# Softmax attention over a graph: when GpSimd waits for the landing of its gathers

## The chip, the cores and the metric

The kernel runs on one core of one Trainium2 chip. The metric is the device time of one execution in microseconds (us); a median over several runs is given where there are several. Engines are called TensorE (PE in the rows), VectorE (DVE), ScalarE (ACT), GpSimd (POOL) and SyncE (SP).

## The reference, cut to what matters

The network has four graph layers over 3125 nodes and 100,000 edges, each applied as `x = x + layer(relu(layer_norm(x)))`: an attention layer with clipped scores, two mean-aggregation layers (one block), a message layer with edge attributes, and a softmax-attention layer followed by a small dense block. Edges come sorted by destination. The change lies in the last one:

```python
h = (x @ W_att).reshape(n, H, D)                 # H = 8 heads, D = 64
src = jnp.concatenate([edge_index[0], loops])    # 100,000 edges and a loop per node
dst = jnp.concatenate([edge_index[1], loops])
e = a_src[src] + a_dst[dst]
e = jnp.where(e > 0, e, SLOPE * e)
m = jax.ops.segment_max(e, dst, num_segments=n)
e = jnp.exp(e - m[dst])
s = jax.ops.segment_sum(e, dst, num_segments=n)
alpha = e / (s[dst] + SM_EPS)
msg = alpha[:, :, None] * h[src]
out = jax.ops.segment_sum(msg, dst, num_segments=n)
```

## The kernel before, in words

The stages run one after the other: set-up and ordering, layer 0, the two mean-aggregation layers, the message layer (`tile_sum`, gathers at L1146), the tables of layer 3, the softmax-attention layer (`attend3`, L1620 to L1984) and the last stage (`finish_layer3`).

In `attend3` the edges are cut into 782 tiles of 128 edges (the last holds fewer). For each tile GpSimd issues one indirect DMA (L1735), a gather of 128 rows of 73 float32 values from `table3` in DRAM: the 64 features of the source node, a one, and its 8 source scores. Tile t lands in buffer t % 320 of `rows` (RING3 = 320). Eight tiles (U = 8) are a batch; all gathers of batch b raise the semaphore `rows_in[b % 12]` (RING = 12), and `landed(b)` names this semaphore and the value at which batch b is complete.

The tiles are worked on in parts of 64 (PART = 64), so there are 12 full parts and one of 14 tiles. For part p, `turn_far` on TensorE waits for the landing of every batch of the part and turns the source scores (L1893). VectorE then scores the part (`score`), finds the maxima per destination and settles them with those of the neighbours (`join`, `settle`, with small transposes on TensorE), ScalarE takes the exponential, and TensorE turns the weights back (`turn_att`).

The sums run in 981 steps of 128 edges against 16 destination nodes; four steps are a group, so a full part has 16 groups, and the last part runs the remaining 54. In each group g VectorE builds the weighted selection matrices (`build`, L1840), TensorE multiplies them with the gathered rows (`sums`, L1929) and raises `sums_ready`, and VectorE adds the result to the accumulator (`accumulate`, L1850). A step k takes the tile k - window, where window is the number of the block of 16 nodes, from 0 to 199; a tile is free for overwriting only when the steps have gone far enough for any window.

The three engines run the same order, written out by hand: in part p, after the group with index 4 (SCORED) the next part is turned and scored, after index 7 (JOINED) it is joined, after index 10 (SETTLED) it is settled. So `turn_far(p + 1)` stands in TensorE's order between the groups of index 4 and 5 of part p, and all that follows on TensorE and VectorE waits for it.

GpSimd's order is the list of gathers with two kinds of waits between them. From t = 320 on, every eighth gather first waits for `sums_ready` (the ring wait: the buffers must be free). And every sixteenth (REST x U) waits until the batch of eight just issued has landed (the landing wait). At t = 64 GpSimd also issues twelve small gathers (`tile_firsts`, L1724). After the last tile it waits for `top_written` and issues 32 more small gathers (L1740). Keys and node values come over SyncE's queue.

Of the kernel before, what the change touches and what calls it, by code (L numbers as in the profile page):

```python
# [32 lines left out]
U = 8  # L33
# [22 lines left out]
RING = 12  # L56
HOTS = 8
IN_ACC = 8
REST = 2
PACK = 16  # L60
BLK = 128
J = 16
# [1553 lines left out]
def part_tiles(p):  # L1616
    return min(PART, TILES - PART * p)


def attend3(nc, m):  # L1620
# [6 lines left out]
    with ExitStack() as stack:  # L1627
# [41 lines left out]
        def landed(b):  # L1669

            return rows_in[b % RING], base[b % RING] + 16 * U * (b // RING) + 16 * min(U, TILES - U * b)
# [47 lines left out]
        @block.gpsimd  # L1719
        def _(pool):  # L1720
            nc.gpsimd.memset(key_i[2][:, :], -1).then_inc(keys_blank, 1)
            def tile_firsts(p, landed):
                n = part_tiles(p)
                pool.indirect_dma_start(tile_first[0:n, p, :], None, m.node_values[:, :],  # L1724
                                        bass.IndirectOffsetOnAxis(ap=m.first_tile[0:n, p:p + 1], axis=0)).then_inc(landed, 16)
            tile_firsts(0, first_in)
            for t in range(TILES):
                if t == PART:
                    for p in range(1, NP):
                        tile_firsts(p, firsts_in)  # L1730
                if t >= RING3 and t % 8 == 0:
                    pool.wait_ge(sums_ready, (t + 7 - RING3 + NW - 1) // STEPS + 1)
                if t and t % (REST * U) == 0:
                    pool.wait_ge(*landed(t // U - 1))
                pool.indirect_dma_start(rows[:, t % RING3, :], None, m.table3[:, :],  # L1735
                                        bass.IndirectOffsetOnAxis(ap=m.tile_src[:, t:t + 1], axis=0)
                                        ).then_inc(rows_in[t // U % RING], 16)
            pool.wait_ge(top_written, 16 * NP)
            for c in range(2 * J):
                pool.indirect_dma_start(found[:, c // J, c % J, :], None, m.reference[:, :],  # L1740
                                        bass.IndirectOffsetOnAxis(ap=m.found_index[:, c // J, c % J:c % J + 1], axis=0)
                                        ).then_inc(found_in, 16)

        @block.vector
        def _(dve):
# [61 lines left out]
            def settle(p):  # L1807

                n = part_tiles(p)
                N_ = slice(0, n)  # L1810
                dve.wait_ge(back, p + 1)
                own(v.tensor_copy(first_last[N_, :, :], small_ps[N_, 4 * PART:4 * PART + 2 * H].rearrange("p (a h) -> p a h", a=2)))
                own(v.tensor_copy(ends[:, 0:1], ends[:, 2 * n:2 * n + 1]))
                if p:
                    _, values = nc.values_load_multi_w_load_instructions(
                        m.start_step[0:1, p - 1:p], engines=[mybir.EngineType.DVE], min_val=0, max_val=KJ - 1,
                        skip_runtime_bounds_check_because="a tile's last step is under KJ - 1")
                    own(v.scalar_tensor_tensor(factor[:, bass.ds(values[0], 1)], small_ps[:, 4 * PART + 2 * H:4 * PART + 2 * H + 1],
                                               m.mask3[:, p:p + 1], m.unmask3[:, p:p + 1], ALU.mult, ALU.add))
                for a, inside in enumerate((in_first, in_last)):  # L1820
                    own(v.tensor_tensor(near[N_, :, :], over(inside[N_, :].unsqueeze(1), (n, H, TILE)),
                                        over(first_last[N_, a, :].unsqueeze(2), (n, H, TILE)), ALU.add))
                    last = v.tensor_tensor(top[N_, :, :], near[N_, :, :], top[N_, :, :], ALU.max)
                    if a == 0:
                        own(last)
                last.then_inc(top_ready, 1)
                dve.wait_ge(top_ready, p + 1)
                v.tensor_tensor(z[N_, :, :], z[N_, :, :], top[N_, :, :], ALU.subtract).then_inc(z_ready, 1)
# [508 lines left out]
```

## Time and profile before

| | us |
|---|---|
| median of 3 runs (5500.31 to 5509.72) | 5507.14 |
| profiled execution, own time | 5506.94 |
| its span | 5505.2 |
| busy: PE / PEld / DVE | 3342.4 / 2166.6 / 3371.7 |
| busy: ACT / POOL | 2178.9 / 2221.2 |

The busy times are over the whole span. Each stage has other limits, so they say little about one of them. A row of a wait gives who waited, the line of the waiting instruction, and after the arrow what came last before it went on. A row of a timeline gives start, duration, engine, line, operation, how many instructions are merged, and in brackets the idle time of that engine just before. "Issue" in such a bracket is time in which the engine waited for nothing that the profile shows. PE is TensorE multiplying, PEld loading weights; the PE clock is the granted share of full speed (1.00 is 2.4 GHz). The chain of work that ended last, as the page has it, goes back only to about 5310 us, into the last stage, so it says nothing on the stage of the change; for that the waits and the timelines have to be read.

### The profile page before, as it was taken

Reading aid. Unit: us, or ns where it says so; the run is one execution under the profiler, and the core shown is the slowest. Engines: PE = TensorE matmul, PEld = TensorE weight load, DVE = VectorE, ACT = ScalarE, POOL = GpSimd, SP = SyncE. Lnnn points to the kernel's source line nnn. Section 1 sums busy time; section 2 is a strip of 40 time slices with the busy share of each in tenths; the row PEclk is TensorE's granted clock in tenths of the full one; section 3 lists DMA queues with packets and bytes.
Section 4 is the critical chain, followed back from the end, with each engine's and each line's share of the span. In section 5 each row is a group of like instructions: output and inputs, shape, how many; then the busy total and the mean of one; then the engine's idle time right before and its main releaser. Section 6 shows DMA issues by size and latency. Waiting matters only on the chain. (4 is left out here: it accounts for less than half of the span.)

```text
span 5505.2 us, 57846 instructions
## 1 busy us (share of the span) xinstructions
PE 3342.4 (61%) x14340; PEld 2166.6 (39%) x14340; DVE 3371.7 (61%) x5764; ACT 2178.9 (40%) x3989; POOL 2221.2 (40%) x2086
## 2 busy tenths in 40 slices
PE   5666669999999999978934433334213434343664
PEld 3555534444444444445623333333103333332652
DVE  5999989999999998931023211111325555554876
ACT  4999968788788787810000000000001102111300
POOL 0000013333333333300057777776477766666200
PEclk8999989999999999989955555555555555555556
DMA  2555554444444444478832242221211212121011
GB/s 69 162 162 163 163 146 111 119 117 112 112 115 117 109 115 108 104 155 180 185 61 49 50 97 50 50 51 22 35 31 33 39 31 38 32 38 31 7 43 32
DMA packets 546241, 474.27 MB, mean 86 GB/s; under 512 B 185773, under 2 KB 439736, under 8 KB 545085
## 3 DMA queue, kind: packets, MB, share of 16 engines
q1 hardware_dynamic: 493723, 416.13, 30.4%
q0 software_dynamic: 52288, 55.34, 6.1%
q8 instruction: 111, 1.82, 0.2%
q14 instruction: 119, 0.97, 0.1%
HBM read 351.39 MB, written 119.84 MB: 86 GB/s over the span
## 5 line engine op out<-in xcount | busy, mean ns | idle before, releaser
L817 PE MATMUL l_sum_ps<-arena,sums 125*65 125x500 f32 (+1 forms) x2600 | 1144.0, 578 | 9.9 <-ACT arena L778 4.8
L1735 POOL DMA_INDIRECT l_rows<-table,tile_src x782 | 775.6, 992 | 355.5 <-issue 224.9
L696 POOL COPY arena<-arena 125x750 f32<-125x750 f32 (+1 forms) x400 | 538.7, 1350 | 896.1 <-PE l_count_ps L806 864.6
L1146 POOL DMA_INDIRECT l_rows<-hidden_rows,tile_src x782 | 794.3, 1016 | 238.2 <-issue 238.2
L762 ACT ACTIVATE arena<-arena,far_left 125x750 f32<-125x750 f32 (+1 forms) x800 | 713.2, 939 | 285.8 <-DVE arena L715 285.8
L715 DVE SCALAR_TENSOR_TENSOR arena<-arena,far_past 125x750 f32<-125x750 f32 (+1 forms) x800 | 804.0, 1046 | 16.4 <-DMA arena<-score_rows 16.4
L726 DVE SCALAR_TENSOR_TENSOR arena<-arena,l_count_ps 125x750 f32<-125x750 f32 (+1 forms) x800 | 735.7, 961 | 99.7 <-PE l_count_ps L806 50.9
L1199 PE MATMUL l_acc_ps<-l_rows,l_hot 128*125 x1612 | 362.3, 414 | 655.6 <-DVE l_rows L1163 642.4
L1199 PEld LDWEIGHTS l_acc_ps<-l_rows,l_hot 128*125 128x125 f32 x1612 | 341.4, 322 | 677.6 <-issue 675.3
L767 ACT ACTIVATE arena<-arena 125x1500 f32<-125x1500 f32 (+1 forms) x400 | 596.1, 1491 | 0.0
L1163 DVE TENSOR_TENSOR l_rows<-l_rows,l_attr 128x512 f32<-128x512 f32 x98 | 69.9, 714 | 820.1 <-DMA l_rows<-hidden_rows,tile_src 820.1
L817 PEld LDWEIGHTS l_sum_ps<-arena,sums 125*65 125x65 f32 x2600 | 352.9, 141 | 541.4 <-issue 541.1
L509 PE MATMUL l0tab_count_ps<-l0tab_pair_hot,l0tab_src_hot 125*125 125x325 bf16 x2592 | 427.4, 307 | 224.9 <-issue 201.1
L1929 PE MATMUL l_sum_ps<-l_rows,l_hot 128*128 x1962 | 477.9, 424 | 77.7 <-DVE l_hot L1840 41.7
L1929 PEld LDWEIGHTS l_sum_ps<-l_rows,l_hot 128*128 128x128 f32 x1962 | 436.0, 328 | 118.4 <-issue 115.9
L806 PEld LDWEIGHTS l_count_ps<-ident,arena 125*125 125x125 f32 x2500 | 314.7, 192 | 392.4 <-issue 338.2
L509 PEld LDWEIGHTS l0tab_count_ps<-l0tab_pair_hot,l0tab_src_hot 125*125 125x125 bf16 x2592 | 329.9, 137 | 322.5 <-issue 311.2
L806 PE MATMUL l_count_ps<-ident,arena 125*125 125x125 f32 x2500 | 371.8, 287 | 130.6 <-POOL arena L696 55.6
L1238 ACT ACTIVATE l_end_dense_sb<-l_end_ps_t 128x500 f32<-128x500 f32 (+1 forms) x7 | 3.7, 542 | 1077.2 <-PE l_end_ps_t L1224 1077.1
L473 DVE TENSOR_SCALAR l0tab_pair_hot<-code_iota,fine_pair_code 125x650 bf16<-125x650 f16 x1296 | 418.2, 392 | 1.1 <-PE l0tab_count_ps L509 1.1
L488 ACT ACTIVATE arena<-node_iota,fine_src_code 125x125 f32<-125x125 f32 x1296 | 405.8, 384 | 0.0
L1893 PE MATMUL l_far_ps<-ident,l_rows 128*64 128x128 f32 (+1 forms) x104 | 24.6, 417 | 542.8 <-DMA l_rows<-table,tile_src 542.8
(442 smaller groups left out, 3211.0 us busy)
## 6 DMA issues: line engine op xcount, KB each, us to landing
arena<-counts SPq DMA_DIRECT2D x300, 328.1 KB
counts<-arena SPq DMA_DIRECT2D x324, 284.4 KB
arena<-counts SPq DMA_DIRECT2D x17, 2843.8 KB
arena<-counts SPq DMA_DIRECT2D x100, 382.8 KB
l_attr<-edge_attr_in SPq DMA_DIRECT2D x97, 256.0 KB, 3.0
arena<-score_rows SPq DMA_DIRECT2D x24, 732.4 KB
l_rows<-hidden_rows,tile_src POOLq DMA_INDIRECT x782, 2.5
l_rows<-table,tile_src POOLq DMA_INDIRECT x782, 2.5
```

What stands on the lines that cost most here:

```text
L509: last = nc.tensor.matmul(self.ps[b][0:P, c, 0:CW // 2], self.src_hot[b][:, t, :], self.pair_hot[b][:, t, c * (CW // 2):(c + 1) * (CW // 2 ...
L696: g.tensor_copy(laid[k % 2][:, 0:n * P].rearrange("p (b v d) -> p b v d", b=n, d=D), raw[k % RAWS][:, 0:n * P].rearrange("p (v b d) -> p b ...
L715: last = v.scalar_tensor_tensor(scores(k)[:, i, :], rows[:, 1, i, :], m.far_past[:, w, h:h + 1], rows[:, 0, i, :], ALU.add, ALU.max)
L726: last = v.scalar_tensor_tensor(here, here, LOWEST, over(count_ps[0:P, c, 0:hi - lo].unsqueeze(1), (P, PAIR, hi - lo)), ALU.max, ALU.mult)
L762: last = nc.scalar.activation(here, here, ACT.Relu, scale=-1.0, bias=m.far_left[:, w, h:h + 1])
L767: nc.scalar.activation(scores(k), scores(k), ACT.Exp, scale=-1.0).then_inc(raised, 1)
L806: last = nc.tensor.transpose(count_ps[0:P, i // per, o:o + P], laid[k % 2][:, i * P:(i + 1) * P], m.ident[0:P, 0:P])
L817: last = nc.tensor.matmul(sum_ps[0:F + 1, c, 0:hi - lo], h_one[:, w, :], z[k % ZS][:, lo:hi], start=(w == 0), stop=(w == W - 1))
L1146: pool.indirect_dma_start(rows[:, b % RING, t, :], None, m.hidden_rows[:, :], bass.IndirectOffsetOnAxis(ap=m.tile_src[:, k:k + 1], axis=0) ...
L1199: last = nc.tensor.matmul(nodes[:, bass.ds(window, 1), :].rearrange("p a f -> p (a f)"), hot[r % HOTS][:, j, :], flat[:, bass.ds(place, 1) ...
L1735: pool.indirect_dma_start(rows[:, t % RING3, :], None, m.table3[:, :], bass.IndirectOffsetOnAxis(ap=m.tile_src[:, t:t + 1], axis=0)).then_ ...
L1929: last = nc.tensor.matmul(sum_ps[g % 4][:, i * (F + 1):(i + 1) * (F + 1)], hot[g % 3][:, i, :, :].rearrange("p h j -> p (h j)"), rows[:, b ...
```

## The change

One constant changes, and the condition and the target of the landing wait. REST was the number of batches between two landing waits, each for the batch just issued; it becomes the distance in batches to the batch waited for, and the wait stands ahead of every batch from t = 48 on.

```diff
-REST = 2
+REST = 6
@@ the gather loop of attend3, on GpSimd
                 if t >= RING3 and t % 8 == 0:
                     pool.wait_ge(sums_ready, (t + 7 - RING3 + NW - 1) // STEPS + 1)
-                if t and t % (REST * U) == 0:
-                    pool.wait_ge(*landed(t // U - 1))
+                if t >= REST * U and t % U == 0:
+                    pool.wait_ge(*landed(t // U - REST))
                 pool.indirect_dma_start(rows[:, t % RING3, :], None, m.table3[:, :],
```

Before, the landing waits stood at t = 16, 32, ..., 768, that is 48 of them. After, they stand at t = 48, 56, ..., 776, that is 92. The number of gathers, their order and their buffers stay.

## Rows read from the trace of the kernel before

**Rows 1.** who waits for whom, 3400 to 5505 us: total us, times, longest.
```profile
PE l_far_ps L1893 <- DMA l_rows<-table,tile_src: 542.8, 12, 130.8
...
DVE l_z L1772 <- PE l_far_ps L1893: 462.4, 12, 70.2
```

**Rows 2.** groups of instructions of GpSimd, whole span (columns: busy, mean ns, idle before).
```profile
L1146 POOL DMA_INDIRECT l_rows<-hidden_rows,tile_src x782 | 794.3, 1016 | 238.2 <-issue 238.2
L1735 POOL DMA_INDIRECT l_rows<-table,tile_src x782 | 775.6, 992 | 355.5 <-issue 224.9 <-DMA l_rows<-table,tile_src 94.6 <-PE l_sum_ps L1929 36.0
```

**Rows 3.** timeline of TensorE, L1893: start us, us, line, [idle before].
```profile
4413.08 1.89 PE L1893 MATMUL l_far_ps<-ident,l_rows 128*64 128x128 f32 x8 [32.50 <-DMA l_rows<-table,tile_src]
...
4602.36 1.90 PE L1893 MATMUL l_far_ps<-ident,l_rows 128*64 128x128 f32 x8 [35.87 <-DMA l_rows<-table,tile_src]
...
4697.06 1.90 PE L1893 MATMUL l_far_ps<-ident,l_rows 128*64 128x128 f32 x8 [35.95 <-DMA l_rows<-table,tile_src]
...
5075.55 1.90 PE L1893 MATMUL l_far_ps<-ident,l_rows 128*64 128x128 f32 x8 [35.30 <-DMA l_rows<-table,tile_src]
...
5134.18 1.91 PE L1893 MATMUL l_far_ps<-ident,l_rows 128*14 128x128 f32 x8
```

**Rows 4.** timeline of GpSimd, 4580 to 4700 us, one part.
```profile
4599.70 0.95 POOL L1735 DMA_INDIRECT l_rows<-table,tile_src  x1 [0.30 <-issue]
...
4602.97 0.95 POOL L1735 DMA_INDIRECT l_rows<-table,tile_src  x1 [2.31 <-DMA l_rows<-table,tile_src]
...
4612.38 0.95 POOL L1735 DMA_INDIRECT l_rows<-table,tile_src  x1 [0.30 <-issue]
...
4617.38 0.95 POOL L1735 DMA_INDIRECT l_rows<-table,tile_src  x1 [4.04 <-PE l_sum_ps L1929]
...
4629.49 0.95 POOL L1735 DMA_INDIRECT l_rows<-table,tile_src  x1 [2.33 <-DMA l_rows<-table,tile_src]
4630.81 1.89 POOL L1735 DMA_INDIRECT l_rows<-table,tile_src  x1 [0.36 <-issue]
...
4652.90 1.38 POOL L1735 DMA_INDIRECT l_rows<-table,tile_src  x1 [2.31 <-DMA l_rows<-table,tile_src]
```

**Rows 5.** timeline of TensorE, 4580 to 4700 us, sums (8 matmuls a group).
```profile
4615.14 1.97 PE L1929 MATMUL l_sum_ps<-l_rows,l_hot 128*128 x8 [0.70 <-DVE l_hot L1840]
4617.30 4.02 PE L1929 MATMUL l_sum_ps<-l_rows,l_hot 128*128 x16 [0.20 <-issue]
...
4639.07 5.76 PE L1929 MATMUL l_sum_ps<-l_rows,l_hot 128*128 x24
```

**Rows 6.** timeline of GpSimd around t = 64.
```profile
4051.07 0.98 POOL L1724 DMA_INDIRECT l_tile_first<-node_values,first_tile  x1 [0.30 <-issue]
4052.36 0.98 POOL L1735 DMA_INDIRECT l_rows<-table,tile_src  x1 [0.31 <-issue]
```

**Rows 7.** waits of GpSimd, 3960 to 4413 us.
```profile
POOL l_rows L1735 <- DMA l_rows<-table,tile_src: 35.0, 18, 3.1
```

**Rows 8.** waits of GpSimd, 4420 to 5076 us.
```profile
POOL l_rows L1735 <- DMA l_rows<-table,tile_src: 55.0, 24, 2.5
```

**Rows 9.** lines L1735, L1146: duration min/median/max; under each, issue to landing.
```profile
L1735 POOL DMA_INDIRECT l_rows<-table,tile_src x782: 946/952/1910, 3950.7 to 5096.8; - x196
...
DMA to landing us min/median/max: 2.4/2.5/4.4
...
L1146 POOL DMA_INDIRECT l_rows<-hidden_rows,tile_src x782: 947/952/1852, 2802.8 to 3834.2; - x196
...
DMA to landing us min/median/max: 2.4/2.5/12.3
```

**Rows 10.** busy time by stretch: PE, PEld, DVE, ACT, POOL, PE clock, DMA.
```profile
4413.00:5075.50 662.50, 248.88 (x1064) 221.26 (x1064) 361.53 (x889) 110.88 (x476) 443.93 (x448) 0.50 0.20 35
```

**Rows 11.** timeline of VectorE beside the gather at 4630.81.
```profile
4630.66 1.22 DVE L1821 TENSOR_TENSOR l_spare<-values,l_first_last 64x1024 f32<-64x1024 f32 x1
```

## Prediction

> **What bounds the kernel now.** The run is a sequence of layers, and only one of them issues the gathers that the diff touches: the softmax-attention layer, from about 3950 us, when GpSimd issues the first of 782 row gathers, up to the final stage. So I looked for who waits for whom in that stretch first. TensorE stands idle 542.8 us in 12 waits ahead of the transposes that open a part (`turn_far`, L1893), each ended by the landing of a gather, and VectorE in turn idles 462.4 us for these transposes [rows 1]. The gather stream sets the pace, not the engines that consume it. GpSimd's own line says what the stream is made of: 775.6 us of issuing (782 x 992 ns) and 355.5 us of idle time ahead of gathers, split into 224.9 us of "issue" (the ordinary 0.30 us between two gathers), 94.6 us until a gather's landing, and 36.0 us until a PE sum [rows 2]. The 94.6 us is the wait that the change is about.
>
> Next I put the parts in order of time. Parts 4 to 11 begin 94.6 us apart (4602.36, 4697.06), the last full one begins at 5075.55, and part 12 (14 tiles) begins at 5134.18 with no idle time ahead of it in the view [rows 3]. So up to the start of part 11 the gathers are on the path; after it the consumers are (54 groups of steps are left, with only 14 gathers), and what GpSimd does there costs nothing. All that follows shifts with the start of part 11, also the final stage.
>
> **One part, gather by gather.** The last gather of part 6 is issued at 4599.70 and lands when TensorE starts, at 4602.36. GpSimd waits for the same landing: it starts batch 0 (eight gathers) of the next part at 4602.97, after 2.31 us of idle time. That batch ends with the gather at 4612.38. Then comes the other wait, on the ring of 320 buffers: batch 1 starts at 4617.38, after 4.04 us, released by a PE sum [rows 4]. The formula at the wait gives 54 groups for t = 328, i.e. the group of index 5 in its part; it is the first that runs behind the VectorE work of scoring, and ends at 4615.14 + 1.97 = 4617.11 [rows 5]. From there a landing wait comes every sixteen gathers (2.33 us at 4629.49, 2.31 us at 4652.90, and a third), and the part ends.
>
> **The change, part by part.**
>
> 1. *Landing waits removed, first five parts.* From t = 16 to t = 304 there are 19 waits. One, at t = 64, costs nothing already (0.31 us idle, after the twelve small gathers of `tile_firsts` have covered the landing) [rows 6]. The other 18 are 35.0 us of idle time [rows 7]. Less the 0.30 us that lies ahead of any gather: 35.0 - 18 x 0.30 = 29.6 us, all on the path, as no ring wait stands before t = 320.
>
> 2. *Landing waits removed in parts 5 to 11.* Each part has four: at batch 0, 2, 4 and 6. The 24 shown between 4420 and 5076 us are 55.0 us, so 2.29 us each, and 1.99 us less the ordinary 0.30 [rows 8]. Those at batches 2, 4, 6 are on the path: 7 parts x 3 x 1.99 = 41.8 us.
>
> 3. *The wait at batch 0 is not a gain.* Without it batch 0 starts 2 us sooner, and GpSimd reaches the ring wait of batch 1 2 us sooner, but the group that releases it stands at a fixed distance behind the start of the part (4617.38 - 4602.36 = 15.0 us, transposes, VectorE's scoring, then the group). The idle time there grows from about 4.0 to about 6.0 us. I cost these waits (t = 320, 384, ..., 704) at nothing; the one of t = 768 lies behind the start of part 11. What is late next is this same chain of 15.0 us. Bounds: nothing, or the full 7 x 1.99 = 13.9 us.
>
> 4. *Do the ring waits of later batches bind once GpSimd is earlier?* Batch 2 would start 8 x 1.26 = 10.1 us after batch 1, at 4627.4 on the clock of the part shown, and needs the group of index 7, which ends at 4617.30 + 4.02 = 4621.3. Batch 4 would start at about 4652.90 - 2 x 2.0 = 4648.9 and needs index 11, which ends a third of the way through the row of 5.76 us at 4639.07, at 4641.0 [rows 4, 5]. Margins of 6 and 8 us: no.
>
> 5. *Waits added.* The new code waits at every eighth gather from t = 48, 92 times instead of 48, for a landing 48 gathers back. Such a gather was issued some 60 us before (48 x 1.26), and the latest landing after an issue is 4.4 us in this stage, the median 2.5 [rows 9]. A wait already met costs nothing that I can see: at t = 64 the idle time is 0.31 us where an ordinary one is 0.30 [rows 6]. Bounds: 0, or 0.06 us each (the gather behind a real wait shows 0.36 us [rows 4]), 5 us in all. I take 0. Behind the waiting instruction on GpSimd's queue are only the next gathers; the key and raw loads are on SyncE and untouched.
>
> 6. *Gathers in closer order.* Does a gather cost more when nothing is drained? The message layer before issues 782 gathers with no landing wait at all: the same minimum and median of 947 and 952 ns, landing 2.5 us at the median, and a pitch of (3834.2 - 2802.8) / 781 = 1.321 us with its own waits in it [rows 9]. Its mean is 1016 ns against 992 here [rows 2]. If the whole 24 ns came with undrained issue, it would be 0.024 x (320 + 7 x 56 = 712 gathers on the path) = 17 us. I take 0, since the medians are equal, and keep 17 us for the range.
>
> The sum: 29.6 + 41.8 = 71.4 us. The profiled execution took 5506.9 us (span 5505.2), 0.2 us under the median of 5507.1 of the three runs. 5506.9 - 71.4 = 5435.5 us, 1.3% less. The period of a part becomes 94.7 - 6.0 = 88.7 us. The consumers have room for it: in parts 5 to 11 VectorE is busy 361.53 of 662.5 us, 51.6 per part, and TensorE less [rows 10]; the idle time of 36 us ahead of the transposes shrinks to about 30. The granted clock of TensorE is 0.50 (1.2 GHz) through this stretch, and TensorE is not on its path except in the 15.0 us chain, so I expect no change from it.
>
> Two rules of the Trainium skill can be held against this. A gather here moves 128 x 73 x 4 B = 37 KB and shows 2.5 us from issue to landing. The Trainium skill, "DMA: Bandwidth & Descriptors", section "Anatomy of one DMA - SWDGE (gpsimd) path", fits about 2.0 us plus bytes over 436 GB/s, an estimate of 2.1 us. By it each removed wait would be 0.4 us smaller, 39 x 0.4 = 16 us less gained, 5451 us; the trace's waits are measured, so I keep them.
>
> The other concerns VectorE. The gather at 4630.81 takes 1.89 us instead of 0.95, beside a VectorE operation that reads two SBUF operands and runs from 4630.66 [rows 4, 11]. The Trainium skill, "SBUF - State Buffer", section "SBUF: two separate sides", says that the two engines share one port pair, held for a whole instruction, and that a GpSimd DMA then waits for its descriptors. By that, waits removed from the busy part of VectorE's cycle put up to 5 more gathers per part beside it. The stage's mean gather is 40 ns over its median [rows 2, 9], so 5 x 0.04 x 12, under 3 us; if each new one were held as long as the worst (0.94 us) it would be 4.7 us per part and eat most of the gain. Nothing in the rows makes the removed places worse than the others.
>
> **The rivals.**
>
> *A. Closer issue costs GpSimd* (term 6, in full): 5506.9 - 71.4 + 17 = 5452 us. For it, the mean of the message layer; against it, the equal median, and that layer has other VectorE work beside it.
>
> *B. The batch-0 waits are a gain too:* 71.4 + 13.9 = 85.3 us, 5421.6 us. It needs the 15.0 us chain to shorten; nothing in the rows does that.
>
> *C. The ring takes everything back in parts 5 to 11:* each removed wait turns into idle time until a PE sum, and only the first 29.6 us stay: 5477 us. It decides if the groups of index 7 to 15 came more than 6 us later than shown.
>
> *D. Slower: a wait on a gather's semaphore costs its time whatever has landed.* Then what counts is the number of waits. On the path there would be 34 from t = 48 to 312 at 1.64 us (29.6/18) and 7 x 6 at 1.99 us: 139 us instead of 71, 5575 us. The point is a cost per passed wait of 71.4/76 = 0.94 us; above it the kernel is slower. For it: nearly every wait shown is alike, 2.3 us. Against it: 2.31 us is just the distance from the last issue (4599.70 + 0.95) to the landing and a restart, and the wait at t = 64 passed in 0.31 us.
>
> **How the numbers follow.** Forecast 0.84, A 0.05, B 0.04, C 0.03, D 0.04. The range takes in A at one end; at the other it goes part of the way to B, for the scatter between executions (5500.3 to 5509.7): 5425 to 5452 us. What the measurement can tell from no change is 0.2%, 11 us. Faster: all but D and a rest in which small losses add up to the gain: 0.94. Same 0.02, slower 0.04.
>
> **What would show it.** In the changed kernel: no idle time of GpSimd until a landing; the ring waits at batch 1 about 6.0 us instead of 4.0, eight of them; parts 88.7 us apart; TensorE's wait ahead of the transposes smaller by some 70 us; first gather of the layer to the start of part 11 1053.5 us instead of 1124.9. Wrong if new idle times of 2 us stand at every eighth gather (D), if ring waits appear at batches 2 to 7 (C), or if the mean gather rises over 1010 ns (A).

## The result and the profile after

The changed kernel takes 5439.96 us (median of 6 runs, 5434.55 to 5447.85) against 5503.94 us before (median of 6, three of them taken beside the changed kernel). The ratio is 0.9884 with a 95% interval of 0.9871 to 0.9897: 64 us less, with an interval of 57 to 71. The forecast was 5435.5 us.

The profiled execution is the quickest of the changed kernel, 5432.34 us, against 5506.94 us before, 74.6 us less. Not all of that is the change's: the first gather of the attention layer starts at 3943.62 instead of 3950.72 us, 7.1 us earlier, through code that is the same in both; over all kernels measured here this start scatters from 3939 to 3958 us. So I measure the stretch that the change touches, from the first gather to the start of part 11: 4998.93 - 3943.62 = 1055.3 us, against 5075.55 - 3950.72 = 1124.8 us before, 69.5 us less (71.4 were forecast). Behind it the changed execution is 2.0 us longer (431.7 against 429.7 us to the span's end): 7.1 + 69.5 - 2.0 = 74.6. How steady this stretch is can be seen in the experiments: four kernels that ought to have the same one have 1054.7 to 1055.3 us.

The gathers of the changed kernel (busy, mean ns, idle before, as in rows 2), and then two rows of waits, of GpSimd and of TensorE (total us, times, longest):

```profile
L1735 POOL DMA_INDIRECT l_rows<-table,tile_src x782 | 784.1, 1003 | 277.5 <-issue 235.6 <-PE l_sum_ps L1929 41.9
```

```profile
POOL l_rows L1735 <- PE l_sum_ps L1929: 41.9, 9, 5.4
```

```profile
PE l_far_ps L1893 <- DMA l_rows<-table,tile_src: 473.4, 12, 126.3
```

GpSimd has no idle time until a landing any more, where rows 2 had 94.6 us. The ring waits are eight of 5.1 to 5.4 us, 5.2 in the mean (the ninth row of the count is an ordinary gap of 0.3 us); they were 3.84 to 4.04 us. The starts of the parts on TensorE (start us, us, idle before):

```profile
4379.12 1.90 PE L1893 MATMUL l_far_ps<-ident,l_rows 128*64 128x128 f32 x8 [26.48 <-DMA l_rows<-table,tile_src]
...
4643.76 1.90 PE L1893 MATMUL l_far_ps<-ident,l_rows 128*64 128x128 f32 x8 [29.48 <-DMA l_rows<-table,tile_src]
...
4998.93 1.89 PE L1893 MATMUL l_far_ps<-ident,l_rows 128*64 128x128 f32 x8 [30.12 <-DMA l_rows<-table,tile_src]
...
5057.55 1.91 PE L1893 MATMUL l_far_ps<-ident,l_rows 128*14 128x128 f32 x8
```

They answer to [rows 3]. Up to the start of part 4 it is 4379.12 - 3943.62 = 435.5 us (462.4 before, so 26.9 less), from there to part 11 it is 619.8 us, 88.5 us a part (662.5 before, so 42.7 less). Idle time ahead of the transposes fell from 36 to 30 us, as foreseen, and the last part still begins with none. One start of a part on GpSimd, which answers to [rows 4]:

```profile
4642.44 0.95 POOL L1735 DMA_INDIRECT l_rows<-table,tile_src  x1 [0.30 <-issue]
...
4647.46 1.60 POOL L1735 DMA_INDIRECT l_rows<-table,tile_src  x1 [0.30 <-issue]
4649.37 1.60 POOL L1735 DMA_INDIRECT l_rows<-table,tile_src  x1 [0.30 <-issue]
4651.27 0.95 POOL L1735 DMA_INDIRECT l_rows<-table,tile_src  x1 [0.30 <-issue]
...
4658.77 0.95 POOL L1735 DMA_INDIRECT l_rows<-table,tile_src  x1 [5.29 <-PE l_sum_ps L1929]
```

The part starts on TensorE at 4643.76 and batch 1 on GpSimd at 4658.77, again 15.0 us later. GpSimd goes on without a wait into batch 0 and then waits longer. But not by 2 us: two gathers of batch 0 take 1.60 us instead of 0.95, where before it was one of 1.58. Those two are what the next section explains.

### The profile page after: what moved, and what is told of

Same layout as the page of the kernel before. It is cut to its first block and busy times, and to the rows that moved or that the text cites. A ratio compares the mean times of both kernels' runs of the same rounds, so it can differ in the third digit from the quotient of the medians.

```text
span 5430.6 us, 57875 instructions
## 1 busy us (share of the span) xinstructions
PE 3334.7 (61%) x14340; PEld 2161.1 (40%) x14340; DVE 3369.1 (62%) x5764; ACT 2179.1 (40%) x3989; POOL 2232.6 (41%) x2086
## 5 line engine op out<-in xcount | busy, mean ns | idle before, releaser
L1735 POOL DMA_INDIRECT l_rows<-table,tile_src x782 | 784.1, 1003 | 277.5 <-issue 235.6
L1146 POOL DMA_INDIRECT l_rows<-hidden_rows,tile_src x782 | 794.4, 1016 | 238.2 <-issue 238.2
L715 DVE SCALAR_TENSOR_TENSOR arena<-arena,far_past 125x750 f32<-125x750 f32 (+1 forms) x800 | 802.5, 1043 | 16.1 <-DMA arena<-score_rows 16.1
L1163 DVE TENSOR_TENSOR l_rows<-l_rows,l_attr 128x512 f32<-128x512 f32 x98 | 69.4, 709 | 820.4 <-DMA l_rows<-hidden_rows,tile_src 820.4
L806 PE MATMUL l_count_ps<-ident,arena 125*125 125x125 f32 x2500 | 370.1, 286 | 132.9 <-POOL arena L696 57.6
L1850 DVE SCALAR_TENSOR_TENSOR acc<-acc,l_factor,l_sum_ps 128x65 f32 x981 | 276.0, 281 | 113.9 <-DVE acc L1850 5.2
```

The source lines that it names most:

```text
L715: last = v.scalar_tensor_tensor(scores(k)[:, i, :], rows[:, 1, i, :], m.far_past[:, w, h:h + 1], rows[:, 0, i, :], ALU.add, ALU.max)
L806: last = nc.tensor.transpose(count_ps[0:P, i // per, o:o + P], laid[k % 2][:, i * P:(i + 1) * P], m.ident[0:P, 0:P])
L1146: pool.indirect_dma_start(rows[:, b % RING, t, :], None, m.hidden_rows[:, :], bass.IndirectOffsetOnAxis(ap=m.tile_src[:, k:k + 1], axis=0) ...
```

## The experiments

All are measured against the kernel before on the same chip. The kernel before had medians of 5498.44, 5505.73 and 5502.05 us on the three chips of the experiments, so ratios compare better than times; the stretch from the first gather to the start of part 11 is the finer measure. Unless said otherwise they are edits of the changed kernel. The diffs show the changed lines alone, with a line or two around them.

**The wait at batch 0 put back.**

```diff
                     pool.wait_ge(*landed(t // U - REST))
+                if t >= RING3 and t % PART == 0:
+                    pool.wait_ge(*landed(t // U - 1))
```

> The changed kernel with the landing wait put back at batch 0 of parts 5 to 12 alone (t = 320, 384, ..., 768). My theory: these waits are absorbed by the ring wait of batch 1, which shrinks by what they cost. First gather to start of part 11 stays at 1055.3 us (changed kernel's profile), the time at 5440 us, and the ring wait falls from about 5.2 to about 3.5 us. Rival (each wait is paid in full): 7 x 1.99 = 13.9 us more, stage 1069 us, time 5454 us.

Measured: 5429.43 us, ratio 0.9878 (0.9862 to 0.9895), stretch 1055.0 us. Its waits on GpSimd:

```profile
POOL l_rows L1737 <- PE l_sum_ps L1931: 31.8, 9, 4.0
...
POOL l_rows L1737 <- DMA l_rows<-table,tile_src: 17.8, 8, 2.3
```

Eight real landing waits of 2.2 us, 17.8 us in all, and the stretch is the same to 0.3 us: the ring wait falls from 5.2 to 3.9 us in the mean and gives back what they cost. It falls by 1.3 us and not by the 1.9 us of a wait, because one of the two long gathers of batch 0 becomes short again. The absorption is shown.

**The waits at batches 2, 4 and 6 put back.**

```diff
                     pool.wait_ge(*landed(t // U - REST))
+                if t > RING3 and t % (2 * U) == 0 and t % PART:
+                    pool.wait_ge(*landed(t // U - 1))
```

> The changed kernel with the landing wait put back at batches 2, 4 and 6 of parts 5 to 11 (21 waits). My theory: each is on the path at 1.99 us, so 41.8 us more: stage 1097 us, time 5482 us, parts 94.2 us apart instead of 88.3. Rival (what the waits removed came back as gathers held longer beside VectorE): the gathers of these parts get shorter again, by about 1 us a part, and only some 35 us are added, 5475 us.

Measured: 5472.94 us, ratio 0.9956 (0.9939 to 0.9972). From part 4 to part 11 it is 659.1 instead of 619.8 us, 39.3 us more, 94.2 us a part. Its waits on GpSimd; the first row also holds five of the 21 landing waits, of 2.1 to 2.5 us, beside the eight ring waits of 5.1 to 5.4 us:

```profile
POOL l_rows L1737 <- PE l_sum_ps L1931: 52.8, 13, 5.4
POOL l_rows L1737 <- DMA l_rows<-table,tile_src: 35.5, 16, 2.3
```

So these 21 waits are paid nearly in full, at 1.87 us each. Part of the gap to 41.8 is the rival's: summed over the gathers t = 320 to 767, the gathers take 1.9 us less than in the changed kernel (447.3 against 449.2 us), 1.5 us of it in batches 1 to 7. That is most of the 2.5 us that are missing, but a fifth of the 7 us that the rival had foreseen.

**A real wait every eight gathers.**

```diff
-                if t >= REST * U and t % U == 0:
-                    pool.wait_ge(*landed(t // U - REST))
+                if t and t % U == 0:
+                    pool.wait_ge(*landed(t // U - 1))
```

> The changed kernel, but the wait ahead of each eight gathers is for the batch just issued (97 real landing waits instead of none). My theory: 38 waits before t = 320 at 1.64 us (62.3 us, the one at t = 64 is covered by the small gathers) and 7 parts x 6 waits (batches 2 to 7) at 1.99 us (83.6 us); batches 0 and 1 are absorbed by the ring wait, which has 4.9 us to give. 146 us more: stage 1201 us, time 5586 us. Rival (absorption fails as well): 7 x 2 x 1.99 = 28 us more on top, 5614 us.

Measured: 5562.6 us, ratio 1.0117 (1.01 to 1.0134), stretch 1186.8 us: 131.5 us more than the changed kernel, not 146. Of the 14.5 us missing, 12 are in the first five parts, 50.3 us against 62.3. One row of its trace there, and the line of its gathers over the whole span:

```profile
4013.24 0.95 POOL L1735 DMA_INDIRECT l_rows<-table,tile_src  x1 [1.70 <-DMA l_rows<-table,tile_src]
```

```profile
L1735 POOL DMA_INDIRECT l_rows<-table,tile_src x782 | 771.3, 986 | 421.9 <-issue 210.0 <-DMA l_rows<-table,tile_src 169.3 <-PE l_sum_ps L1929 42.6
```

A landing wait in the early parts costs 1.70 - 0.30 = 1.40 us. My 1.64 was a mean of rows 7 that included a few long ones (up to 3.15 us). And a stream with more waits in it has shorter gathers: 986 ns in the mean against 1003.

**A met wait ahead of every gather.**

```diff
-                if t >= REST * U and t % U == 0:
+                if t >= REST * U:
```

> The changed kernel with the same wait for a landing 48 gathers back ahead of every gather from t = 48, 734 waits instead of 92, all of them met long before. My theory: a met wait costs nothing visible, stage 1055.3 us, time 5440 us, idle time ahead of a gather 0.30 us. Rival: 0.06 us each (the idle time of 0.36 us seen behind real waits); about 630 more on the path give 38 us, time 5478 us. Rival D of the prediction, a fixed cost of some 2 us a wait, would give over 1200 us more.

Measured: 5430.07 us, ratio 0.9885 (0.9868 to 0.9901), stretch 1055.3 us, to the tenth that of the changed kernel. Idle time of "issue" is 235.7 us against 235.6. A met wait with no real one behind it costs nothing, so rival D is refuted.

**A distance of 16 gathers instead of 48.**

```diff
-REST = 6
+REST = 2
```

> The changed kernel with the wait for the batch issued 16 gathers ago instead of 48 (REST = 2 in the new form, 95 waits). My theory: the newest of these gathers was issued 8 x 1.26 = 10 us ago and lands after 2.5 us, so no wait is real: stage 1055.3 us, time 5440 us. Rival (the distance of 48 matters, as landings sometimes run late): real waits until a landing appear in the trace and the time rises by their sum.

Measured: 5433.91 us, ratio 0.9865 (0.985 to 0.988), stretch 1054.7 us. The trace puts 34 gaps down to a landing, but they are the ordinary ones:

```profile
POOL l_rows L1735 <- DMA l_rows<-table,tile_src: 10.4, 34, 0.3
```

10.4 us in 34 times is 0.31 us each, as long as any gap. The distance of 48 buys nothing over 16; what counts is not to wait for the batch just issued.

**The next part scored one group later.** This goes for what is late next.

```diff
-SCORED, JOINED, SETTLED = 4, 7, 10
+SCORED, JOINED, SETTLED = 5, 8, 11
```

> The changed kernel with the next part turned and scored after the group of index 5 instead of 4 (and joined after 8, settled after 11), so that the group that frees the buffers of batch 1 runs ahead of the transposes. My theory: the ring wait of 5.2 us at batch 1 of parts 5 to 11 disappears (4.9 us each over the ordinary 0.30), the gather stream has no wait left, and the stage is 7 x 4.9 = 34 us shorter: stage 1021 us, time 5406 us, parts about 83.5 us apart. The next limit, the group of index 7 for batch 2, would come some 17 us after the start of a part against 20 us needed. Rival: the ring wait moves to batch 2 and nothing is gained, 5440 us.

Measured: 5409.99 us (median of 5), ratio 0.9827 (0.9813 to 0.984), stretch 1029.3 us. On the same chip the kernel with a distance of 16, which has the changed kernel's stretch, took 5433.91 us, so this is 24 us better than the changed kernel and 1.7% better than the one before. Its gathers, and two starts of parts:

```profile
L1735 POOL DMA_INDIRECT l_rows<-table,tile_src x782 | 793.2, 1014 | 238.3 <-issue 238.3
```

```profile
4389.33 1.90 PE L1893 MATMUL l_far_ps<-ident,l_rows 128*64 128x128 f32 x8 [25.86 <-DMA l_rows<-table,tile_src]
...
4983.10 1.90 PE L1893 MATMUL l_far_ps<-ident,l_rows 128*64 128x128 f32 x8 [25.72 <-DMA l_rows<-table,tile_src]
```

All 782 gathers have only the ordinary gap ahead of them: no wait of either kind is left. The parts are 84.8 us apart. But the gain is 26.0 us, not 34: the mean gather rose from 1003 to 1014 ns, 9 us over 782, 8.2 us of it in batches 1 to 7 of parts 5 to 11.

**The same, with the old waits.** The edit above, made to the kernel before.

> The kernel before with the same later scoring (5, 8, 11). My theory: the ring wait of 4.0 us at batch 1 goes (3.64 us each over the ordinary, 7 parts, 25.5 us): 5504 - 25.5 = 5478 us, stage 1099 us, and now the landing wait of batch 0 is paid in full. So the step from this kernel to the one with both changes is 5478 - 5406 = 72 us plus nothing hidden, that is 29.6 + 28 x 1.99 = 85 us less what the gathers are held longer, against 64 to 70 us with the old scoring. Rival (batch 0's wait never mattered): the step is the same with either scoring.

Measured: 5491.34 us (5480.61 to 5497.08), ratio 0.9968 (0.9955 to 0.9982), stretch 1107.6 us, 17.2 us less than the kernel before instead of 25.5; here too the mean gather rises, from 992 to 1002 ns. The step to the kernel with both edits is 1107.6 - 1029.3 = 78.3 us, with the old scoring it was 69.5. The waits at batch 0 come out where nothing absorbs them any more: 8.8 us of the 13.9 that I had put on them. The rest is lost to longer gathers: those of batch 0 take 4.8 us more in sum (62.5 against 57.6 us over seven parts).

**One VectorE operation three times.** What makes gathers longer? The candidate is a VectorE operation with two operands in SBUF, the on-chip memory of the tiles, and none in PSUM, where TensorE writes its results (names ending in `_ps`).

```diff
-                    own(v.tensor_tensor(near[N_, :, :], over(inside[N_, :].unsqueeze(1), (n, H, TILE)),
+                    for _ in range(3):
+                        own(v.tensor_tensor(near[N_, :, :], over(inside[N_, :].unsqueeze(1), (n, H, TILE)),
                                         over(first_last[N_, a, :].unsqueeze(2), (n, H, TILE)), ALU.add))
```

> The changed kernel with the VectorE operation at L1821 (both operands and result in SBUF, 64x1024, 1.22 us) issued three times instead of once, same values, 4 more per part, 52 in all. It lies where VectorE has slack: settling ends 5 us later and batch 4 has 8 us of margin. Theory (VectorE holds a port that GpSimd needs to issue): each added operation holds a gather by up to 0.9 us, some 2 to 3 us a part, 25 to 35 us in all, time about 5468 us. Rival (the long gathers have another cause): gathers keep their mean, the time stays at 5440 us, or grows only by the last part's share of 5 us.

Measured: 5435.12 us, ratio 0.9871 (0.9856 to 0.9886), stretch 1052.4 us: no loss there, a mean gather of 999 ns. Behind the stretch it is 437.5 us to the span's end against 431.7, near the 5 us foreseen for the last part. The theory as I had put it has fallen. The timelines of this kernel beside each other, GpSimd and then VectorE, say why:

```profile
4673.63 0.95 POOL L1735 DMA_INDIRECT l_rows<-table,tile_src  x1 [0.30 <-issue]
4674.89 0.95 POOL L1735 DMA_INDIRECT l_rows<-table,tile_src  x1 [0.30 <-issue]
```

```profile
4672.53 3.72 DVE L1822 TENSOR_TENSOR l_spare<-values,l_first_last 64x1024 f32<-64x1024 f32 x3
```

The first of the three operations ends at about 4673.75, the second at 4675.00 (a period of 1.25 us). The gathers start at 4673.63 and 4674.89, each 0.12 us before an end, with a period of 1.257 us. They run in step. In six of the 22 triples of the stretch a gather does start inside the first operation; it ends 0.83 us after that operation, the next one starts 0.30 us later, and that is again 0.12 us before the end of the second, so only one gather is held. The long gathers of the changed kernel show the rule: look at VectorE beside the two long ones above.

```profile
4647.02 1.22 DVE L1773 SCALAR_TENSOR_TENSOR l_z<-l_z 64x1024 f32<-64x1024 f32 x1
4648.27 1.87 DVE L1774 TENSOR_TENSOR l_far_ps<-l_z,l_raw 64x1024 f32<-64x1024 f32 x1
4650.18 2.29 DVE L1778 TENSOR_TENSOR_SCAN l_far_ps<-l_gate,l_far_ps 64x1024 f32<-64x1024 f32 x1
```

The gather of 4647.46 starts inside L1773, which ends at 4648.24, and ends at 4649.06, 0.82 us later. That of 4649.37 starts inside L1774, which ends at 4650.14, and ends at 4650.97, 0.83 us later. The next, at 4651.27, lies inside the scan, which has one operand in PSUM, and takes 0.95 us. A gather that starts inside such an operation ends 0.82 us after the operation's end; one that starts before the operation, or within the last 0.13 us of it, is not lengthened. In the changed kernel's stretch 107 gathers start inside such an operation with more than 0.2 us of it left; 101 are held, and the six others start within 0.04 us of the operation's start. The other way round, 106 of the 110 gathers over 1.02 us end 0.78 to 0.84 us behind the end of such an operation, half of them (55) behind L1840 of `build`. The other four end 0.82 to 0.83 us behind L1757, which has one operand, in SBUF; no run here tests that kind.

**An operation that can't keep step.**

```diff
                 own(v.tensor_copy(ends[:, 0:1], ends[:, 2 * n:2 * n + 1]))
+                for _ in range(2):
+                    own(v.tensor_tensor(raw[N_, :, :], raw[N_, :, :], raw[N_, :, :], ALU.max))
```

> The changed kernel with two VectorE operations added per part while it settles: the maximum of raw with itself, 64x2048, both operands in SBUF, about 2.2 us each, values unchanged. The theory now: a gather that starts inside a VectorE operation with two SBUF operands is held and ends 0.82 us after that operation. Tripling L1821 showed nothing because its period of 1.25 us is that of the gathers (1.257 us), so each gather starts just before an operation ends. Operations of 2.2 us can't keep that step: each holds one gather by 1 to 2 us, 2 to 3.3 us a part, 24 to 38 us over the twelve parts: first gather to start of part 11 1080 to 1093 us, time 5458 to 5470 us, long gathers of over 2 us in the trace. Rival (no holding by such operations): stage 1055 us, time 5434 us plus some 4 us of the last part.

Measured: 5472.15 us, ratio 0.9943 (0.9921 to 0.9965), stretch 1087.0 us, 31.7 us more, with a mean gather of 1043 ns and a longest of 2.98. GpSimd and VectorE in one part of it:

```profile
4689.23 2.11 POOL L1735 DMA_INDIRECT l_rows<-table,tile_src  x1 [0.30 <-issue]
4691.64 2.01 POOL L1735 DMA_INDIRECT l_rows<-table,tile_src  x1 [0.30 <-issue]
4693.95 1.66 POOL L1735 DMA_INDIRECT l_rows<-table,tile_src  x1 [0.30 <-issue]
```

```profile
4688.22 4.60 DVE L1815 TENSOR_TENSOR l_raw<-l_raw 64x2048 f32<-64x2048 f32 x2
...
4693.57 1.22 DVE L1823 TENSOR_TENSOR l_spare<-values,l_first_last 64x1024 f32<-64x1024 f32 x1
```

The second of the two operations ends at 4692.82 and the second gather at 4693.65, 0.83 us later; L1823 ends at 4694.79 and the third at 4695.61, 0.82 later. VectorE has the time for these 4.6 us (in the changed kernel it idled 28 to 29 us a part ahead of L1772 from part 5 on), and still they cost 2.9 us a part (31.7 us over the eleven parts settled in the stretch), through GpSimd. The ring waits are unchanged, and the durations of all gathers grow by 31.8 us in sum, as much as the stretch: each of the 22 added operations of the stretch held one gather, 29.3 us together. The holding is shown. The Trainium skill, "SBUF - State Buffer", section "SBUF: two separate sides", says that VectorE with two SBUF inputs and a GpSimd operation that reads SBUF share one pair of ports, that whichever starts first has it for the whole instruction, and that the other is blocked for as long. The rows agree for GpSimd: the held gathers end after the operation, and an operation that starts second holds nothing. They do not show the other direction: L1774 above starts 0.03 us after the end of L1773, in the midst of the gather of 4647.46, and takes 1.87 us, as it does where no gather runs at its start; L1773 and L1821 take 1.22 us either way. VectorE was not seen to wait for a gather.

**Two waits in a row.** The kernel before, with a second wait, long met, ahead of the landing waits from t = 48 to 304.

```diff
+                if 6 * U <= t < RING3 and t % (REST * U) == 0:
+                    pool.wait_ge(*landed(t // U - 6))
                 if t and t % (REST * U) == 0:
                     pool.wait_ge(*landed(t // U - 1))
```

> The kernel before with a second wait, met long before, ahead of the landing waits from t = 48 to 304. The landing waits there leave 1.77 us of idle time (1.64 over the ordinary at the mean), those behind t = 320, which have the ring wait ahead of them, 2.25 to 2.33 us. Theory: the second wait ahead of a real one costs the 0.5 us, as GpSimd works it off in order. Then the 16 idle times become about 2.3 us and the start of part 4 comes 8 us later: 470 us after the first gather instead of 462.4. Rival (landing takes longer in the later parts): they stay at 1.77 us.

Measured once: 5511.43 us beside a median of 5502.05 for the kernel before. A row of its timeline:

```profile
4096.20 0.95 POOL L1737 DMA_INDIRECT l_rows<-table,tile_src  x1 [2.29 <-DMA l_rows<-table,tile_src]
```

The same wait (t = 96) had 1.70 us in the kernel before. The 16 waits went to 2.2 to 2.4 us, and the start of part 4 came 468.5 us after the first gather instead of 462.4: 6.1 us more, not 8, as the few long waits there (up to 3.15 us in the kernel before) came out shorter. A met wait is free where no real wait follows; ahead of a real one it costs about 0.5 us. The time of this single execution lies within the scatter of the kernel before (5497.35 to 5518.89 us), so the reading rests on the 16 rows. The cause stays open.

## Why the prediction was right, and where its steps were off

The bound (the gather stream up to the start of part 11, the consumers after it) held. The period of a part was forecast at 88.7 us and is 88.5; TensorE's wait ahead of the transposes fell by 69.4 us, to 473.4; the last part still starts with no wait.

*Term 1*, first five parts: 29.6 forecast, 26.9 measured. The waits went in full, but the gathers of these parts took 2.7 us more, held beside VectorE. *Term 2*, batches 2, 4 and 6: 41.8 forecast, 42.7 measured from part 4 to part 11, and 39.3 when put back. The two misses, 2.7 us too little and 0.9 too much, cancel in part. *Term 3*, the batch-0 wait costs nothing: right, and shown from both sides, by putting it back (stretch 1055.0 us) and by taking the absorber away (the step grows by 8.8 us). Its size was off: the ring wait was to grow to 6.0 us and is 5.2, as a second gather of the batch is held. *Term 4*, no ring wait at later batches: right, there are eight, all at batch 1. *Term 5*, added waits: 0, shown with 734 of them.

*Term 6* is the step that missed. I took 0 because the medians are equal, and they still are (952 ns). The cost sits in the tail: the mean rose from 992 to 1003 ns, 8.5 us in all. Of that 5.0 us lie in batch 0 of parts 5 to 11, where the ring wait takes them back, so the path pays 3.0 us, nearly all of it in the first five parts. With no wait of any kind the mean reached 1014 ns, next to the 1016 of the message layer [rows 2]. So rival A's 24 ns exist, but not as a cost of undrained issue: 110 gathers of the changed kernel's stretch take over 1.02 us where 85 did before, beside operations that were there all along, and in the message layer of the kernel before 100 of the 111 gathers over 1.02 us end 0.82 to 0.83 us behind a VectorE operation with two SBUF operands (98 of them behind L1157 or L1163). What I had said of this rule (3 us, up to 5 more gathers a part) was the right size for the change itself, though it was not in the sum, and too small for the version without the ring wait, where it took a quarter of the 34 us expected.

Rivals B and C did not happen: no 15.0 us chain shortened and no ring wait moved to a later batch. That the median came out only 4.5 us over the forecast is in part luck: the gain is 64 us (57 to 71) where 71.4 were forecast, and the forecast had set out from an execution 3 us above what proved to be the median before. Of the 7.4 us of gain that are missing, 1.9 are in the stretch. The rest no row explains; it looks like scatter, as the three experiments with the same stretch came out 68.4, 69.0 and 71.8 us under the kernel before.

## What to carry to other kernels

Count a removed wait only as far as the next wait on the same queue: of the four in each part, the one just ahead of the ring wait was worth nothing until the ring wait itself went. A wait for the batch just issued costs about the landing time less the issue time (2.5 - 0.95 us; 1.4 to 2.0 us measured); one two batches back costs nothing. And when a queue of gathers is the bound, look at the mean of its instructions and not the median: what VectorE does beside it, even in its own slack, can be on the path.

## What the runs showed of the hardware that I had not expected

A gather on GpSimd takes 0.95 us, but one that starts inside a VectorE operation with two SBUF operands ends 0.82 us after that operation, up to 2.98 us in all. VectorE itself was not held by a gather: its operations took as long inside one as outside. Operations whose period (1.25 us) is that of the gathers (1.257 us) slip between them and cost nothing; two of 2.3 us cost 2.9 us a part. A long-met wait ahead of a real one on GpSimd lengthens the idle time from 1.7 to 2.3 us, while 734 met waits on their own cost nothing.
